# A DLRM tower with gathered and one-hot table rows: loads in 112 + 13 partitions, TensorE's loop rearranged

## What was changed

The hot tables are loaded in two transfers, of partitions 0 to 111 and 112 to 124, and in another order of places. TensorE waits once for all one-hots of a table, not once for each two chunks. The visits of the three PSUM banks and the order of the step are new on all engines: one lot of hot tables and one group of transposes in turn. The products of side 0 are made at the end of the preceding step, ahead of the last two groups of transposes of side 1; those of side 1 stay at the loop's start. 32 transposes of the identity go ahead of TensorE's first table. ScalarE's and VectorE's steps (not shown) follow the same order, `hidden1` and its split being done by halves.

```diff
@@ -5,6 +5,7 @@
 P = 128
 PAIR = 2
 RING = 10
+WARM = 32
 
 
...
@@ -78,13 +79,12 @@
         return units_of(h)[-1] + 1
 
     NT = 3
-    LATE = range(3, len(LOTS) - 1)
-    VISITS = [("hot", 0, 0), ("T", 0, 0), ("T", 0, 1), ("hot", 0, 1)] \
-        + [("T", 0, q) for q in range(2, len(GROUPS))] + [("hot", 0, 2)] + [("hot", 0, m) for m in LATE] \
-        + [("T", 1, 0), ("T", 1, 1), ("hot", 0, len(LOTS) - 1)] + [("T", 1, q) for q in range(2, len(GROUPS))]
+    VISITS = [(("hot", 0, 0), 0), (("T", 0, 0), 1), (("hot", 0, 1), 2), (("T", 0, 1), 1), (("T", 0, 2), 0),
+              (("hot", 0, 2), 2), (("T", 0, 3), 1), (("T", 0, 4), 0), (("T", 1, 0), 1), (("hot", 0, 3), 0),
+              (("T", 1, 1), 1), (("hot", 0, 4), 2), (("T", 1, 2), 1), (("T", 1, 3), 1), (("T", 1, 4), 2)]
+    VISITS, BANK = [v for v, _ in VISITS], [k for _, k in VISITS]
     assert sorted(VISITS) == sorted([("T", s, q) for s in range(SIDES) for q in range(len(GROUPS))]
                                     + [("hot", 0, m) for m in range(len(LOTS))])
...
@@ -142,8 +142,9 @@
         A, B_, SCRATCH, STAGE, HID2 = range(5)
         places = [rows_flat[:, 0:8 * D], rows_flat[:, 8 * D:16 * D], scratch[:, :], stage[:, :],
                   hid2[:, :, :].rearrange("p m b -> p (m b)")]
-        PLACE_OF = [A, B_, SCRATCH, STAGE, A, B_, SCRATCH] + [STAGE] * (HOT - 7)
-        IN_ROWS = 6
+        PLACE_OF = [A, B_, SCRATCH, A, B_, STAGE, SCRATCH, STAGE, SCRATCH]
+        IN_ROWS = 5
+        EVEN = R // 16 * 16
 
         bankT = [pb(f"bankT{k}") for k in range(NT)]
         bankZ = pb("bankZ")
...
@@ -252,7 +253,11 @@
                 _, previous = user_of_place(n)
                 if previous is not None:
                     sp.wait_ge(split_ready, previous + 1)
-                sp.dma_start(view, source).then_inc(staged[place], 16)
+                if n < HOT:
+                    sp.dma_start(view[0:EVEN], source[0:EVEN]).then_inc(staged[place], 16)
+                    sp.dma_start(view[EVEN:R], source[EVEN:R]).then_inc(staged[place], 16)
+                else:
+                    sp.dma_start(view, source).then_inc(staged[place], 16)
 
             def refill(f):
 
...
@@ -278,18 +283,20 @@
             load_whole(0)
             load_ids(0, (1, IDS_EARLY), ids_early_loaded)
             load_whole(1)
+            load_whole(2)
             load_ids(0, (IDS_EARLY, HOT), ids_late_loaded)
             sp.dma_start(idx[:, 1:TILES, :], cold_ids[:, 1:TILES, :]).then_inc(idx_loaded, 16)
             load_dense(0, 0)
-            load_whole(2)
+            load_whole(5)
             load_whole(3)
-            for n in range(4, WHOLES):
+            load_whole(4)
+            load_whole(6)
+            for dst, src in ((w3s[:, :], w3), (b1s[:, :], b1), (b2s[:, :], b2)):
+                sp.dma_start(dst, src).then_inc(small_loaded, 16)
+            sp.wait_ge(split_ready, IN_ROWS)
+            load_dense(0, 1)
+            for n in range(7, WHOLES):
                 load_whole(n)
-                if n == IN_ROWS:
-                    for dst, src in ((w3s[:, :], w3), (b1s[:, :], b1), (b2s[:, :], b2)):
-                        sp.dma_start(dst, src).then_inc(small_loaded, 16)
-                    sp.wait_ge(split_ready, IN_ROWS)
-                    load_dense(0, 1)
             refill(0)
             refill_late(0)
...
@@ -340,14 +347,21 @@
                     wait(pe, bankT_free[k], before)
...
+                pe.wait_ge(onehot_ready, f * U + units_through(h))
+                for u in units_of(h):
+                    for n in range(PAIR):
+                        hot_chunk(h, u, n)
+
+            def hot_chunk(h, u, n):
+
+                lot = LOTS[h // PER_LOT]
+                k = BANK[VISITS.index(("hot", 0, h // PER_LOT))]
                 o = bankT[k][:, (h - lot[0]) * SB:(h - lot[0] + 1) * SB]
-                for u in units_of(h):
-                    pe.wait_ge(onehot_ready, f * U + (u + 1))
-                    for n in range(PAIR):
-                        c = UNITS[u][1] + n
-                        for x in range(2):
-                            last = nc.tensor.matmul(o, table[h][x][0:R, c, :], onehot[0:R, u % RING, n, :],
-                                                    start=c == x == 0, stop=c == CH[h] - 1 and x == 1)
+                c = UNITS[u][1] + n
+                for x in range(2):
+                    last = nc.tensor.matmul(o, table[h][x][0:R, c, :], onehot[0:R, u % RING, n, :],
+                                            start=c == x == 0, stop=c == CH[h] - 1 and x == 1)
+                if n == PAIR - 1:
                     last.then_inc(onehot_used, 1)
 
             def transpose_group(f, side, q):
@@ -361,19 +375,32 @@
                     last = nc.tensor.transpose(bankT[k][:, n * P:(n + 1) * P], rows[side][:, slot, :], ident[:, :])
                 last.then_inc(bankT_full[k], 1)
 
-            def products(i, side):
-
-                upto = VISITS.index(("hot", 0, len(LOTS) - 1)) if side == 0 else len(VISITS) - 1
+            def product(side, b):
+                x, at = featT[side], b * N
+                a, g = b // S, b % S
+                return nc.tensor.matmul(gram[side][a * S:(a + 1) * S, g, 0:N - 1], x[:, at:at + S],
+                                        x[:, at + 1:at + N], start=True, stop=True)
+
+            def samples(part, parts):
+                return [a * S + g for g in range(part * S // parts, (part + 1) * S // parts) for a in range(P // S)]
+
+            def products_first(i):
+
+                upto = VISITS.index(("hot", 0, len(LOTS) - 1))
                 for k in range(NT):
-                    pe.wait_ge(bankT_free[k], i * per_step[k] + BANK[:upto + 1].count(k))
-                if side:
-                    pe.wait_ge(y_taken, i + 1)
-                x = featT[side]
-                for g in range(S):
-                    for a in range(P // S):
-                        at = (a * S + g) * N
-                        last = nc.tensor.matmul(gram[side][a * S:(a + 1) * S, g, 0:N - 1], x[:, at:at + S],
-                                                x[:, at + 1:at + N], start=True, stop=True)
+                    needed = [n for n in range(upto + 1) if BANK[n] == k and VISITS[n][:2] != ("T", 1)]
+                    pe.wait_ge(bankT_free[k], i * per_step[k] + BANK[:needed[-1] + 1].count(k))
+                for b in samples(0, 1):
+                    last = product(0, b)
+                last.then_inc(gram_full, 1)
+
+            def products_second(i):
+
+                for k in range(NT):
+                    pe.wait_ge(bankT_free[k], i * per_step[k] + per_step[k])
+                pe.wait_ge(y_taken, i + 1)
+                for b in samples(0, 1):
+                    last = product(1, b)
                 last.then_inc(gram_full, 1)
 
             def transpose_pairs(i, side):
...
@@ -422,53 +449,68 @@
                                             start=c == 0, stop=c == M2 - 1)
                 last.then_inc(bankH_full[1], 1)
 
-            def hot_tables(f, tables):
-                for h in tables:
-                    hot_table(f, h)
-
-            def transpose_groups(f, side, groups):
-                for q in groups:
-                    transpose_group(f, side, q)
-
             def step(i, more=True):
 
                 f = i + 1
-                products(i, 0)
-                products(i, 1)
+                products_second(i)
                 if more:
                     hot_table(f, 0)
                 transpose_pairs(i, 0)
                 if more:
+                    transpose_group(f, 0, 0)
                     hot_table(f, 1)
                 transpose_pairs(i, 1)
                 if more:
-                    transpose_groups(f, 0, (0, 1))
-                    hot_tables(f, (2, 3))
-                    transpose_groups(f, 0, range(2, len(GROUPS)))
-                layer1(i)
-                if more:
-                    hot_tables(f, (4, 5))
+                    hot_table(f, 2)
+                    transpose_group(f, 0, 1)
+                layer1(i, 0)
+                if more:
+                    hot_table(f, 3)
+                    transpose_group(f, 0, 2)
+                layer1(i, 1)
+                if more:
+                    hot_table(f, 4)
+                    transpose_group(f, 0, 3)
+                    transpose_group(f, 0, 4)
                 layer2(i)
                 if more:
+                    hot_table(f, 5)
+                layer3(i)
+                if more:
+                    transpose_group(f, 1, 0)
                     hot_table(f, 6)
-                layer3(i)
-                if more:
-                    hot_tables(f, range(7, LOTS[-1][0]))
-                    transpose_groups(f, 1, (0, 1))
-                    hot_tables(f, LOTS[-1])
-                    transpose_groups(f, 1, range(2, len(GROUPS)))
-
-            for side in range(SIDES):
-                pe.wait_ge(slack_ready, side + 1)
+                    hot_table(f, 7)
```

(162 more changed lines are left out.)

## The computation

```python
e = jnp.stack([tbl_0[ids[:, 0]], ..., tbl_25[ids[:, 25]]], axis=1)      # 2048 x 26 x 128
combined = jnp.concatenate([r_dense_features[:, None, :], e], axis=1)
inter = jnp.einsum('bnd,bmd->bnm', combined, combined)
z = jnp.concatenate([r_dense_features, inter[:, TRIU_I, TRIU_J]], axis=1)
h = jnp.concatenate([z, r_dense_features], axis=1)                     # 607 wide
h = jnp.maximum(h @ W_top1 + b_top1, 0.0)                              # 512
h = jnp.maximum(h @ W_top2 + b_top2, 0.0)                              # 256
y = h @ W_top3                                                         # 1
```

## The kernel as it stood

| what | value |
|---|---|
| time, median of 3 runs | 500.25 us (499.91 to 500.74) |
| profiled execution: its own time / its span | 501.95 us / 500.1 us |
| mean granted TensorE clock | 0.826 |
| TensorE matmul busy | 356.3 us (71%) |
| VectorE busy | 265.4 us (53%) |
| GpSimd busy (gathers) | 261.7 us (52%) |
| ScalarE busy | 162.0 us (32%) |
| one one-hot, VectorE (L613, 608 of them) | 375 ns |
| low part of one table, VectorE (chain of waits) | 1.24 us |
| 16 hot matmuls of one table, TensorE (chain of waits) | 1.92 us |

### Profiler output for the unedited kernel

The page is one execution under the profiler, slowest core; times in us unless marked ns, Lnnn a source line. Parts: engine busy times, 40 slices in busy tenths (PEclk is TensorE's granted clock), DMA queues, the critical chain, the costliest instruction groups (busy, mean ns, idle before and its releaser), DMA issues.

```text
span 500.1 us, 15035 instructions
## 1 busy us (share of the span) xinstructions
PE 356.3 (71%) x6256; PEld 333.5 (67%) x6256; DVE 265.4 (53%) x850; ACT 162.0 (32%) x246; POOL 261.7 (52%) x280
## 2 busy tenths in 40 slices
PE   0644635799459993899459983899469974799666
PEld 0643634789359973789459973899468954798555
DVE  2573627478418672477427672467428671457221
ACT  1044234062403551162403450162405350162402
POOL 6704777777774757275753757275754757000000
PEclk9957957799858996699858996699859995699859
DMA  6433545232322232031312232032312232000000
GB/s 166 154 129 123 126 165 162 56 101 55 113 58 68 63 93 58 25 96 57 96 46 61 62 96 58 20 98 62 88 46 75 54 97 56 14 1 0 4 3 0
DMA packets 16009, 36.30 MB, mean 73 GB/s; under 512 B 5589, under 2 KB 7901, under 8 KB 15938
## 3 DMA queue, kind: packets, MB, share of 16 engines
q0 software_dynamic: 8704, 17.84, 13.5%
q1 hardware_dynamic: 7234, 17.34, 10.5%
HBM read 35.15 MB, written 0.01 MB: 70 GB/s over the span
## 4 chain that ended last, share of the span: by engine, by line
PE 60%; issue 17%; DMA 10%; ACT 8%; DVE 3%; SPq 1%; ACTq 0%; DVEq 0%
PE bankT L349 29%; DMA scratch<-in_tbl 7%; PE bankH L375 7%; PE gram L375 6%; PE bankH L390 5%; PE bankH L392 5%; PE bankH L391 5%; ACT featT L511 4%; DMA stage<-in_tbl 2%; ACT featT L498 2%; PE bankH L421 2%; PE bankT L361 1%; PE bankZ L384 1%; DVE onehot L613 1%; DVE table_low L594 1%
## 5 line engine op out<-in xcount | busy, mean ns | idle before, releaser
L315 POOL DMA_INDIRECT rows<-in_tbl,idx x272 | 260.9, 959 | 163.6 <-issue 78.9
L349 PE MATMUL bankT<-onehot,table_high 125*128 125x256 f32 x608 | 167.9, 310 | 43.6 <-ACT featT L511 24.5
L613 DVE TENSOR_SCALAR onehot<-ids_wide,row_no 125x256 fp32r<-125x256 int32 x608 | 182.8, 375 | 13.3 <-PE bankT L349 7.6
L349 PEld LDWEIGHTS bankT<-onehot,table_high 125*128 125x128 f32 x608 | 128.5, 211 | 51.6 <-issue 24.4
L349 PE MATMUL bankT<-onehot,table_low 125*128 125x256 f32 x608 | 162.5, 301 | 0.0
L349 PEld LDWEIGHTS bankT<-onehot,table_low 125*128 125x128 f32 x608 | 128.6, 211 | 0.0
L498 ACT COPY featT<-bankT 128x512 f32<-128x512 f32 (+1 forms) x80 | 82.4, 1176 | 0.0
L375 PE MATMUL gram<-featT 128*32 128x26 f32 x2048 | 32.2, 224 | 50.5 <-issue 50.4
L375 PEld LDWEIGHTS gram<-featT 128*32 128x32 f32 x2048 | 29.3, 143 | 54.4 <-issue 53.8
L517 ACT CAST pairsT_high<-bankZ 128x384 fp32r<-128x384 f32 x16 | 7.7, 480 | 168.8 <-PE bankZ L384 168.8
L511 ACT COPY featT<-bankT 128x256 f32<-128x256 f32 (+1 forms) x80 | 43.6, 663 | 57.2 <-PE bankT L349 57.2
(11 more groups left out here) (51 smaller groups left out, 305.6 us busy)
## 6 DMA issues: line engine op xcount, KB each, us to landing
ids_wide<-in_hot_ids SPq DMA_DIRECT2D x8, 640.0 KB
rows<-in_tbl,idx POOLq DMA_INDIRECT x272, 2.6
ids_wide<-in_hot_ids SPq DMA_DIRECT2D x7, 512.0 KB, 3.9
rows<-in_tbl SPq DMA_DIRECT2D x4, 500.0 KB
stage<-in_tbl SPq DMA_DIRECT2D x2, 625.0 KB
rows<-in_dense SPq DMA_DIRECT2D x16, 64.0 KB
scratch<-in_tbl SPq DMA_DIRECT2D x2, 500.0 KB
scratch<-in_w_pairs SPq DMA_DIRECT2D x1, 512.0 KB
```

What stands on the lines that cost most here:

```text
L315: nc.gpsimd.indirect_dma_start(rows[side][:, slot, :], None, cold[slot - 1][:, :], bass.IndirectOffsetOnAxis(ap=idx[:, f * SIDES + side, s ...
L349: last = nc.tensor.matmul(o, table[h][x][0:R, c, :], onehot[0:R, u % RING, n, :], start=c == x == 0, stop=c == CH[h] - 1 and x == 1)
L613: last = nc.vector.tensor_scalar(onehot[0:R, u % RING, n, :], ids_wide[0:R, h, :], row_no[sizes.index(CH[h])][0:R, c + n:c + n + 1], None, ...
```

## Timing with the edit

New time over old: 0.810, so faster.

| | before | after |
|---|---|---|
| time, median | 500.08 us (499.6 to 500.74, 4 runs) | 405.2 us (404.1 to 406.39, 4 runs) |
| ratio | | 0.810, 95% interval 0.807 to 0.813 |
| span of the profiled execution | 500.1 us | 404.5 us |
| first gram products begin | 81.3 us | 55.1 us |
| from there to the last step's first products, 7 steps | 385.3 us (55.0 each) | 317.8 us (45.4 each) |

So of the 95.6 us between the spans the fill gives 26.2, the seven steps 67.5 and the end 1.9. I had forecast 448 us (426 to 468), with 20, 28 and 2. The starts are TensorE's first records of gram products in each step, read from its timeline.

A forecast was written before the change was run, and what follows sets the result against it. Two bounds: table filling until about 81 us, held by loads, then TensorE's eight steps of some 55 us. Sum: 500 - 20 (filling) - 28 (seven steps) - 2 (last) = 450 us; forecast 448 us, range 426 to 468.

The forecast's parts named there:

- what a step gains: TensorE's loop steps: three breaks instead of five save 3 us, clock and bank waits 1 us more; seven steps give 28 us.
- A packet's start is what helps: TensorE's loop: beginning it at an instruction packet's start, not inside one, leaves fewer breaks around the 512 gram product records.
- Products behind table matmuls find their packet ready: TensorE's step: 256 gram product records moved behind table matmuls, which run slowly enough for a packet to be ready.
- The fill: Table filling before the loop: DMA stops limiting, VectorE sets the end, loop reached at about 59 us instead of 79; 20 us.
- The end: The last step, after the seven others: claimed to gain 2 us.
- The feared loss: TensorE waiting for a whole table's one-hots: 1.1 us at nine tables in seven steps, 70 us, giving 520 us; slower 0.05.

## Review

### Why the prediction was too high

**The main cause.** The time fell from 500 to 405 us because TensorE's loop came to lie on seven packets of instructions in place of eight (a packet is 256 instructions, fetched in one transfer), and was then no longer fetched anew in each pass. With nothing but 64 idle instructions ahead of the loop the kernel before took 429.3 us, 71 of the 95 us; instruction packets fell from 66 to 12, and a step from 55 to 43.6 us. The loads in 112 and 13 partitions are nearly all of the rest: alone they gave 482.9 us, and both edits together 409.6 us. All that was rearranged (step order, banks, split products, fewer waits, warm-up) is worth the remaining 4 to 7 us, apart from where it put the loop. The start near a packet's boundary was intended; that the loop then lies on seven packets, and what this is worth, I had not seen, so that much is luck. With 18 of the 32 warm-up transposes left out, 36 instructions, the changed loop touched eight packets and the kernel took 423.6 to 447.3 us.

**Step that failed: what a step gains.** I forecast 4 us a step: of the five stops around the gram products, 10.9 us in all, three would stay, since I took the arrival of a packet every 3.5 to 4.3 us to be a cost of each pass. It is so only while the loop is fetched. In the changed kernel all breaks go from the third step on: 10.9 us of stops become 2.2 us of waits for ScalarE's copies, and in about a step the granted clock rises from 0.82 to 0.96, and TensorE's busy time falls from 43.6 to 40.5 us. The last five of the seven steps take 43.3 us each, 12 us less than before; the first two still pay the fetching, so that seven give 67.5 us where I had 28. I had added up a gain of 50 us, and the profiled executions differ by 95.6: of the 45.6 us that were missing, 39.5 lie in these steps. (Timed by the products of side 1, which both kernels make after the same work, the steps give 76.0 us.) The sign was there to read: the queue of instruction packets on the page of before showed 66 packets, about eight for each pass, for a loop that never changes. I read the breaks and did not ask why a loop is fetched again.

**"A packet's start is what helps": the right place, the wrong reason.** The changed loop does begin near a boundary, 16 instructions in. But with 170 idle instructions ahead of it, which put its start 186 instructions into a packet and still on seven, the changed kernel took 409.3 us and fetched 13 packets. With 25 more, which carry it into an eighth, it took 431.0 to 456.2 us. What counts is how many packets the loop touches.

**"Products behind table matmuls find their packet ready": not what happened.** With the products left at the loop's start and only the loop's position changed, they ran unbroken as well (512 records from 176.4 to 184.7 us). The split even adds a wait of 1.8 us for ScalarE; with the last transposes ahead of the first products the kernel took 395.1 us.

**The fill: right for the loads.** I forecast 20 us, VectorE setting the end at 59 us. The loads alone bring the first products from 81.3 to 60.6 us, and VectorE's one-hots and low parts do lie on the changed kernel's chain of waits from 24 to 43.8 us; two loads of weights and their splits, which I did not have, end it. The changed kernel's first products come at 55.1 us, 26.2 less, but they now stand ahead of two groups of transposes. Those of side 1, which need both sides, come at 68.5 in place of 86.2 us, 17.7 less, where the loads alone gave 66.3 us: the new order and places did not shorten the fill further. With tables in one transfer again the changed kernel took 421.9 us, 17 more. That 125 rows go over few engines is my reading of the shares (31.0% of the engines busy while the chain waits on loads, against 57.4%); no view here splits them by engine. The Trainium skill, "DMA: Bandwidth & Descriptors", in the section on why a DMA increments its semaphore by 16, says that a transfer uses the largest number of engines up to 16 that divides its outer dimension: by that rule 5 for 125 rows, 16 for 112 and 13 for 13. The shares agree with it.

**The end: the number right, its reason not shown.** I forecast 2 us for the last step; measured were 1.9. But with the loop moved alone the kernel before needed 33.7 us from the last step's first products, in place of 33.6. The last step lies behind the loop, and its packets are fetched once in both kernels. What gave the 1.9 us was not tested, so the match is luck.

**The feared loss did not come.** TensorE's waiting for a whole table's one-hots might have cost 70 us. With the finer waits put back the changed kernel took 402.1 us, so the coarser ones cost 3 to 5 us: from 155 to 370 us TensorE waited for one-hots at four places only, 1.5 us in all.

**What stays open.** A loop that touches eight packets isn't always fetched again: in the profiled executions every pass with 44 or 76 instructions in the eighth and a length of 1630, every second pass with 46 and a length of 1602, one of six with 21. What decides it was not found, nor why the kernel before with 32 idle instructions ahead was 2.9% slower than without.

### What to carry to other kernels

Look at the row of instruction packets: in a loop that should be fetched once, packets in every pass are a cost, and idle time put down to issue, a fixed number of records apart, is where it falls. Count the packets that the loop touches; a few idle instructions ahead of it can take one away, and the same few can put it back when other code changes. Load tables in a number of rows that spreads over all DMA engines, the odd rows apart.

### What the runs showed of the hardware

TensorE ran loops of 1602 to 1631 instructions from the third pass on without fetching, if they touched seven packets of 256; in those that touched eight it fetched some or all passes anew, at 3.5 to 4.3 us a packet where 128 small products need 2 us. The Trainium skill, "Runtime: NRT & Kernel Launch", section "Instruction fetch mechanics", gives TensorE 128 KiB of instruction memory in blocks of 256 instructions, which would be eight. The packet size agrees; that loops on seven were kept, and those on eight not or not always, is shown by these runs alone. The same section says that a taken branch out of the current two pages forces a fetch; the branch back over seven packets in the changed kernel disagrees, as no packet was fetched for it from 150 to 350 us. And the cost of a fetched loop was not only its stops: without them the granted clock of a step rose from 0.82 to 1.00, 2.4 GHz throughout, in the kernel that only moved its loop.
